# Last batch of a graph attention kernel: factor rows spread by TensorE into PSUM, five blocks accumulated together, layer norm without per-block GpSimd steps

### What is the reference?

```python
def gat_layer(x, mask, W, a_src, a_dst, bias, concat):
    xl = (x @ W).reshape(B, N, H, F)
    asrc = jnp.einsum('bnhf,hf->bnh', xl, a_src)
    adst = jnp.einsum('bnhf,hf->bnh', xl, a_dst)
    e = jax.nn.leaky_relu(asrc[:, :, None, :] + adst[:, None, :, :], 0.2)
    attn = jax.nn.softmax(jnp.where(mask[..., None], e, -1e9), axis=1)
    out = jnp.einsum('bsdh,bshf->bdhf', attn, xl)
    out = out.reshape(B, N, H * F) if concat else out.mean(axis=2)
    return out + bias
mask = (adj > 0) | jnp.eye(N, dtype=bool)[None]
h = jax.nn.elu(gat_layer(x, mask, W1, att_src1, att_dst1, b1, concat=True))
h = gat_layer(h, mask, W2, att_src2, att_dst2, b2, concat=False)
return _layernorm(x + h, axis=-1)      # eps 1e-05
```

### What was edited?

Only the last two iterations are touched. In iteration 8 the row G is no longer stored to and loaded from memory: TensorE transposes a column of `ug2`, broadcast over 128 columns, for each of the eight source tiles, and puts the row on all partitions in two PSUM banks, from which VectorE reads it. Five target blocks are accumulated together, and the eight blocks have banks of their own. VectorE makes four low parts of the values and the first two weight tiles already in iteration 7. The verdict's comparisons move ahead of the last batch's finishing. Late residuals of batch 7 get their bias on VectorE in two instructions, those of batch 6 on GpSimd one block at a time. The layer norm of the first five blocks is made as a group, with one GpSimd instruction for their deviations; blocks 5 to 7 follow one by one, each with one GpSimd instruction, and are normalised by VectorE.

```diff
--- before
+++ after
@@ -57,7 +57,8 @@
     L_FOLD2 = T
     L_CHAIN2 = 0
     L_GROW2 = 8
-    L_JUDGE = S1 + 2
+    L_JUDGE = S1
+    L_TOGETHER = 5
     L_X = (14, 16, 17, 19)
     L_ADJ = (20, 21, 22, 23)
     L_LAST_RESIDUALS = 24
@@ -65,7 +66,7 @@
     L_LOW2 = 16
     L_P2 = 3 * T
     L_CHAIN2_LAST = S1 + 4
-    L_GROW2_LAST = S1 + 5
+    L_SPREAD2_LAST = S1 + 5
 
     g1_rows = nc.dram_tensor("g1_rows", (H, N), F32).ap()
     g2_rows = nc.dram_tensor("g2_rows", (1, N), F32).ap()
@@ -79,8 +80,8 @@
 
 
         acc = [ps(f"acc{k}", [P, 512]) for k in range(4)]
-        proj_ps = ps("proj_ps", [P, 512])
-        xtr_ps = ps("xtr_ps", [P, 512])
+        pair_ps = ps("pair_ps", [P, 1024])
+        proj_ps, xtr_ps = pair_ps[:, 0:512], pair_ps[:, 512:1024]
         htr_ps = ps("htr_ps", [P, 512])
         misc_ps = ps("misc_ps", [P, 512])
 
@@ -157,6 +158,12 @@
         stats = sb("stats", [P, 4, 6])
         mv = sb("mv", [P, 4, 2])
         rstd = sb("rstd", [P, 4, 2])
+        last_rden = sb("last_rden", [P, T])
+        last_stats = sb("last_stats", [P, T, 6])
+        last_mv = sb("last_mv", [P, T, 2])
+        last_var = sb("last_var", [P, T])
+        last_rstd = sb("last_rstd", [P, T])
+        last_shift = sb("last_shift", [P, T])
 
         def one_pass(split, pass_ctx, semaphores):
 
...
@@ -310,6 +323,16 @@
 
                 return xtr_ps if n % 2 == 1 else proj_ps
 
+            def closes(i):
+
+                return isinstance(i, int) and i == B
+
+            def agg2_bank(i, d):
+
+                if closes(i):
+                    return (acc[0], acc[1], acc[2], htr_ps, misc_ps, acc[3], proj_ps, xtr_ps)[d]
+                return acc[d % 4]
+
             def mask_slot(i, s):
 
                 if first(i, 0):
@@ -335,8 +358,8 @@
 
             def blocks2(i, d):
 
-                together = not has(i)[0] and d < 4
-                return (range(4) if d == 0 else ()) if together else (d,)
+                together = closes(i) and d < L_TOGETHER
+                return (range(L_TOGETHER) if d == 0 else ()) if together else (d,)
 
             def run(engine, body):
 
@@ -380,8 +403,6 @@
 
                 def share_G2(i):
                     hold(sp, grow2_ready, i)
-                    if isinstance(i, int) and i == B:
-                        hold(sp, p2_ready, (B - 1) * T)
                     sp.dma_start(g2_rows.rearrange("a (t c) -> (a t) c", c=P), grow2).then_inc(g2_stored, 16)
                     hold(sp, g2_stored, 16 * i)
                     sp.dma_start(G2[:], g2_rows[0].partition_broadcast(P)).then_inc(G2_loaded, 16)
@@ -396,7 +417,10 @@
                     sp.dma_start(y_tile(b, d), x[b, d * P:(d + 1) * P, :]).then_inc(late_loaded[b - (B - 2)], 16)
 
                 def store_y(b, d):
-                    hold(sp, y_ready, b * T + d + 5)
+                    if closes(b + 1) and d >= L_TOGETHER:
+                        hold(sp, last_normalised, d - L_TOGETHER + 1)
+                    else:
+                        hold(sp, y_ready, b * T + d + 5)
                     sp.dma_start(out[b, d * P:(d + 1) * P, :], y_tile(b, d)).then_inc(out_stored[d % XR], 16)
 
                 def body(i, par):
@@ -431,8 +455,6 @@
                             hold(sp, g1_stored, 16 * (i + 2))
                             for q in range(2):
                                 load_G1(i + 1, q)
-                        if ends(i) and L == L_GROW2_LAST:
-                            share_G2(B)
                         if l2 and not is_late(i - 1) and L in range(L_P2 + 3, L_P2 + 3 + XR):
                             load_residual(i - 1, L - L_P2 - 3, i)
                         for s in range(AR, T):
@@ -567,7 +589,7 @@
 
                 def turn_holds():
                     pe.wait_ge(holds_ready, 1)
-                    pe.wait_ge(grow2_ready, B)
+                    pe.wait_ge(y_summed, B * T + 5)
                     nc.tensor.transpose(turned_ps[0:1, :], holds[:], ident[:]).then_inc(holds_turned, 1)
 
                 def products(dst, buf, s, d, v, v_hi, v_lo):
@@ -602,21 +624,34 @@
                     pe.wait_ge(ug2_ready, i)
                     nc.tensor.transpose(misc_ps[0:T, 2 * P:3 * P], ug2[:, 1, :], ident[:]).then_inc(grow2_turned, 1)
 
+                def spread_rows2():
+
+                    pe.wait_ge(ug2_ready, B)
+                    pe.wait_ge(v2_raw, B * T)
+                    for t in range(T):
+                        last = nc.tensor.transpose(pair_ps[:, t * P:(t + 1) * P], ug2[:, 1, t:t + 1].broadcast_to([P, P]), ident[:])
+                    last.then_inc(G2_spread, 1)
+
                 def aggregate2(i, par, blocks):
                     v, v_s = v2_buffers(i)
                     for d in blocks:
-                        if d >= 4:
+                        if closes(i):
+                            if d < 3:
+                                pe.wait_ge(y_summed, B * T + d - 3)
+                            elif d == L_TOGETHER:
+                                pe.wait_ge(y_summed, B * T)
+                            elif d > L_TOGETHER:
+                                pe.wait_ge(p2_ready, B * T)
+                        elif d >= 4:
                             pe.wait_ge(y_summed, i * T + d - 3)
-                        elif has(i)[0]:
+                        else:
                             pe.wait_ge(z0_ready, i * S1 + S1 + d - 3)
-                        else:
-                            pe.wait_ge(y_summed, i * T + d - 3)
                     for s in range(T):
                         if 0 in blocks:
                             pe.wait_ge(v2_ready, (i - 1) * T + s + 1)
                             pe.wait_ge(p2_ready, (i - 1) * T + s + 1)
                         for d in blocks:
-                            last = products(acc[d % 4][:, 0:D + 1], par, s, d, v[:, s, 0:D + 1],
+                            last = products(agg2_bank(i, d)[:, 0:D + 1], par, s, d, v[:, s, 0:D + 1],
                                             v_s[:, s, 0, 0:D + 1], v_s[:, s, 1, 0:D + 1])
                             if s == T - 1:
                                 last.then_inc(agg2_done, 1)
@@ -632,7 +667,7 @@
                             turn_amax2(i)
                         if l1 and l2 and L == L_CHAIN2 + 3:
                             spread_A2(i)
-                        if split and not l1 and l2 and L == L_JUDGE + 1:
+                        if split and closes(i) and L == S1 + 6:
                             turn_holds()
                         if l1 and l2 and L == L_GROW2:
                             turn_grow2(i)
@@ -661,8 +696,8 @@
                             turn_amax2(B)
                         if ends(i) and L == L_CHAIN2_LAST:
                             spread_A2(B)
-                        if ends(i) and L == L_GROW2_LAST:
-                            turn_grow2(B)
+                        if ends(i) and L == L_SPREAD2_LAST:
+                            spread_rows2()
 
                 def program():
                     if split:
@@ -772,6 +807,11 @@
                         nc.scalar.mul(v_s[:, :, 0, D] if split else v[:, :, D], E2[:], VSCALE)
                     dst = v_s[:, n, 0, 0:D] if split else v[:, n, 0:D]
                     nc.scalar.activation(dst, raw2[:, n, 0:D], ACT.Copy, scale=E2[:, n:n + 1]).then_inc(v2_hi, 1)
+
+                def layer_norm_last(d):
+                    act.wait_ge(last_shift_ready, 1)
+                    nc.scalar.activation(y_tile(B - 1, d), y_tile(B - 1, d), ACT.Identity, bias=last_shift[:, d:d + 1],
+                                         scale=last_rstd[:, d:d + 1]).then_inc(y_ready, 1)
 
                 def layer_norm(i, d):
                     act.wait_ge(shift_ready, (i - 1) * T + d + 5)
@@ -825,8 +865,6 @@
                                 finish_v2(B, n)
                         if l1 and l2 and L == L_GROW2 + 1:
                             copy_grow2(i)
-                        if ends(i) and L == L_GROW2_LAST + 1:
-                            copy_grow2(B)
                         if nxt and L == L_CHAIN1 + 4:
                             act.wait_ge(clamped1, 2 * (i + 2))
                             nc.scalar.activation(E1[:], aC[:], ACT.Exp).then_inc(E1_ready, 1)
@@ -841,7 +879,9 @@
                             if l2:
                                 act.wait_ge(g2_stored, 16 * i)
                             nc.scalar.copy(grow1[:], misc_ps[0:H * T, 2 * P:3 * P]).then_inc(grow1_ready, 1)
-                        if l2 and 0 <= L - S1 - 3 < T:
+                        if closes(i) and L < L_TOGETHER:
+                            layer_norm_last(L)
+                        if l2 and not closes(i) and 0 <= L - S1 - 3 < T:
                             layer_norm(i, L - S1 - 3)
                         if l1 and L in elu_slot:
                             elu_exp(i, elu_slot.index(L))
@@ -881,21 +921,31 @@
                     pool.wait_ge(res_loaded[d % XR], 16 * (2 * b + d // XR + 1))
```

(105 more changed lines are left out.)

### Where does the old version spend its time?

How to read it: one execution, slowest core, us unless ns; L and a number is a source line. 1 busy time by engine, 2 the same in 40 slices (tenths; PEclk the granted TensorE clock), 3 DMA queues, 4 the chain that set the end, 5 groups by cost and what they waited for, 6 DMA issues and landing times.

```text
span 889.4 us, 24708 instructions
## 1 busy us (share of the span) xinstructions
PE 797.2 (90%) x9409; PEld 728.8 (82%) x9409; DVE 724.1 (81%) x1588; ACT 566.5 (64%) x1781; POOL 182.7 (21%) x263
## 2 busy tenths in 40 slices
PE   3478988999999999999999999999999999969973
PEld 2377877988898988988898988988898988968753
DVE  5798659789887989879887989879897988994372
ACT  2655876876758675885758675785759675634401
POOL 0000000011620136001530036001620036161212
PEclk9869998999999999999999999999999999989987
DMA  8301340234121442334121341333224041500111
GB/s 269 119 34 55 115 143 25 79 126 143 59 86 56 136 149 63 97 126 137 62 91 56 121 162 59 103 126 133 66 85 149 9 160 59 169 1 1 36 43 47
DMA packets 45585, 83.53 MB, mean 94 GB/s; under 512 B 5584, under 2 KB 31888, under 8 KB 45456
## 3 DMA queue, kind: packets, MB, share of 16 engines
q1 hardware_dynamic: 45456, 81.84, 27.8%
HBM read 73.27 MB, written 8.55 MB: 92 GB/s over the span
## 4 chain that ended last, share of the span: by engine, by line
PE 54%; DVE 24%; ACT 9%; issue 6%; POOL 4%; DMA 2%; SPq 0%; POOLq 0%; ACTq 0%; DVEq 0%
PE acc L579 11%; PE acc L581 10%; PE acc L580 10%; DVE p L935 7%; DVE p L942 6%; PE proj_ps L545 6%; PE xtr_ps L545 5%; PE proj_ps L521 4%; PE misc_ps L521 4%; PE htr_ps L529 2%; POOL rstd L875 2%; PE xtr_ps L495 2%; DVE v L1094 2%; DVE hT L955 2%; PE acc L521 1%
## 5 line engine op out<-in xcount | busy, mean ns | idle before, releaser
L579 PE MATMUL acc<-v,p 128*128 128x129 f16 (+1 forms) x2560 | 508.1, 233 | 17.5 <-DVE p L935 10.2
L581 PE MATMUL acc<-v,p 128*128 128x129 f16 (+1 forms) x2560 | 507.6, 232 | 0.0
L580 PE MATMUL acc<-v,p 128*128 128x129 f16 (+1 forms) x2560 | 507.6, 231 | 0.0
L935 DVE SCALAR_TENSOR_TENSOR p<-G,ug,mask 128x1024 f32<-128x1024 f32 x256 | 329.2, 1288 | 1.0 <-DMA G<-g_rows 0.7
L579 PEld LDWEIGHTS acc<-v,p 128*128 128x128 f16 x2560 | 253.4, 99 | 27.3 <-issue 17.7
L580 PEld LDWEIGHTS acc<-v,p 128*128 128x128 f16 x2560 | 252.6, 99 | 14.9
L581 PEld LDWEIGHTS acc<-v,p 128*128 128x128 f16 x2560 | 251.2, 98 | 7.5
L681 ACT ACTIVATE z<-acc,rden 128x128 f32<-128x128 f32 x256 | 90.6, 365 | 67.8 <-DVE rden L947 67.6
L882 POOL TENSOR_TENSOR y<-y,bias 128x256 f32<-128x256 f32 x48 | 44.8, 938 | 429.0 <-DMA y<-in_x_dram 426.8
L529 PE MATMUL htr_ps<-ident,z 128*128 128x128 f32 x256 | 70.6, 281 | 15.8 <-ACT z L692 12.0
L755 ACT ACTIVATE raw<-raw,E 128x128 f32<-128x128 f32 x256 | 81.2, 392 | 0.0
(11 more groups left out here) (118 smaller groups left out, 1060.8 us busy)
## 6 DMA issues: line engine op xcount, KB each, us to landing
adj<-in_adj_dram SPq DMA_DIRECT2D x64, 512.0 KB, 4.8
G<-g_rows SPq DMA_DIRECT2D x40, 512.0 KB, 4.0
x_t<-in_x_dram SPq DMA_DIRECT2D x64, 128.0 KB, 2.1
y<-in_x_dram SPq DMA_DIRECT2D x48, 128.0 KB, 4.1
out_dram<-y SPq DMA_DIRECT2D x48, 128.0 KB, 1.7
raw<-in_x_dram SPq DMA_DIRECT2D x16, 128.0 KB, 3.6
out_dram<-raw SPq DMA_DIRECT2D x16, 128.0 KB, 1.7
hT<-in_L_gnn_W_dram SPq DMA_DIRECT2D x2, 256.0 KB, 2.9
```

Of the source, the lines that this page charges most:

```text
L579: nc.tensor.matmul(dst, p_hi, v_lo, start=(s == 0), stop=False)
L580: nc.tensor.matmul(dst, p_hi, v_hi, start=False, stop=False)
L581: return nc.tensor.matmul(dst, p_lo, v_hi, start=False, stop=(s == T - 1))
L935: nc.vector.scalar_tensor_tensor(out=p[:, (par + u) % 2, s, :], in0=G1[:, u % 2, :], scalar=ug1[:, par, 0, s * H + u:s * H + u + 1], in1=m ...
```

### How fast was the old version?

| | |
|---|---|
| median of 3 runs | 891.79 us (890.37 to 892.78) |
| the profiled execution | 891.18 us, span 889.4 us, granted TensorE clock 0.967 |
| PE (TensorE matmul) busy | 797.2 us (90%) |
| DVE (VectorE) busy | 724.1 us (81%) |
| ACT (ScalarE) busy | 566.5 us (64%) |
| POOL (GpSimd) busy | 182.7 us (21%) |
| chain that ended last | PE 54%, DVE 24%, ACT 9%, issue 6%, POOL 4%, DMA 2% |

### What happened to the run time?

Faster: a run takes 1.5% less time than it did.

The changed kernel takes 877.73 us (median of 4 runs, 876.43 to 878.45) against 891.08 us before: the ratio is 0.9849, with a 95% interval of 0.9825 to 0.9874, so it is faster by 13.4 us. The profiled execution took 878.45 us, with a span of 876.5 us and a granted TensorE clock of 0.977. That is outside the predicted range.

The account below looks back on a forecast made before the run. The prediction took TensorE, then a chain of small steps, to bound the last stretch, and VectorE after the change. Last tile normalised near 874.2 against 879.3 us, a gain of about 5.1, gave 886.7 us, range 884.0 to 889.6.

Parts of the forecast that it names:

- the end part: From 843.1 us to the last layer norm: last tile normalised near 874.2 us against 879.3, a gain of about 5.1 us.
- The standstill between the batches: Between the last two batches: TensorE's 6.2 us wait nearly vanishes, from about 845.4 to 845.7 us, then full clock.
- Nearly even rates of weight tiles and products: Five joint blocks: VectorE's 1.2 us a tile and 0.4 a low part against 1.65 us of products; end near 859.3.
- The costs ahead of it: Before the last batch: eight transposes add about 1.7 us on TensorE; VectorE's bias pass may delay the second projection 0.5 us.
- VectorE sets the end: After the five blocks: VectorE is free near 866 us, then three serial blocks; TensorE would be done at 867.5.
- The five blocks' sums, statistics and factors: After the five blocks' products: about 6.2 us on VectorE at 1.2 us a block, with GpSimd's power near 0.8.
- the three blocks after it: Blocks 5 to 7 at the end: serially about 2.8 us each, GpSimd's power inside each.
- The way to the other side: Last batch: PSUM weights take twice the time, blocks 5 to 7 4 us each; about 897 us; slower by over 0.3%: 0.04.

### Why was the prediction wrong?

**The main cause: a term was missing.** The kernel became 13.4 us faster, and about 7 us of it came from a stretch between 776 and 809 us, ahead of the end part, which the prediction counted from 843 us on. The kernel before made 16 bias additions to residual tiles on GpSimd in one go, from 775 to 794 us, beside the layer 1 weights and the low parts of the values on VectorE. They slowed each VectorE instruction with two tensors in SBUF: 1.66 us instead of 1.26 for a weight tile, 0.95 instead of 0.48 for a low part. VectorE was busy all the time there and paced the kernel; these differences sum to 6.2 us, and TensorE, which ran dry and came back at half clock, added 0.9 us. The change moves eight additions to VectorE (in two instructions) and spreads six of the other eight in time; two still run at 775 us. With these additions on GpSimd merely started later in the kernel before, and nothing else changed, it took 882.76 us instead of 890.91; with half of them later, 887.6; with all of them put back in the changed kernel, 883.31 instead of 877.73. The prediction took the move of the additions only as a cost, of 0.5 us on VectorE, and put at nothing what they had been costing where they were; that was the step that failed. The diff shows the move, but the prediction did not ask what the additions had been slowing.

The Trainium skill, SBUF — State Buffer, section Who interferes with whom, says that only the port pair shared by VectorE and GpSimd causes contention, and its section SBUF: two separate sides that the pair is an exclusive lock, taken by a VectorE instruction with two SBUF inputs only against a GpSimd one that reads SBUF. The traces agree in what is slowed: instructions with both tensors in SBUF by 0.4 to 0.5 us, the reciprocal (0.15 us) and the residual sum (0.48 us), which read the aggregated block in PSUM, not at all, while 16 additions took 18.7 us beside VectorE's two-tensor work and 12.1 us mostly without it. The traces do not record the lock itself.

**The standstill between the batches (right).** The prediction said that four low parts and two weight tiles made ahead would close the 6.2 us gap and keep the clock. It measured 0.30 us, and a clock of 1.00 in the five joint blocks. With the preparation put back to its old place the kernel lost 5.9 us: 4.6 us of standstill, and 15.9 us for the blocks instead of 13.8.

**Nearly even rates of weight tiles and products (right).** Between the first and the last of the five blocks' products lay 13.8 us, by 13.2 us of products at full speed; the forecast had 13.6. A weight tile read from PSUM took 1.28 us, as one from SBUF (1.26).

**The costs ahead of it (right in kind, one a little too high).** The prediction had 1.7 us for eight transposes on TensorE; they took 1.09 us. The bias pass on VectorE, which had 0.5 us, delayed the write of the hidden layer, and with it the second projection, by 0.36 us: the write began 0.39 us after its input from ScalarE was ready, against 0.03 us in the kernel before. Another 0.3 us, which the prediction did not have, was lost just ahead of the transposes, where one of the spread additions on GpSimd ran beside three small VectorE instructions on the verdict's bounds: the three took 0.60 us, not 0.30.

**VectorE sets the end (right), at a price that was too high.** The prediction said that from the five blocks on the end is set by VectorE, with GpSimd's power inside, and not by TensorE. The five blocks' sums, statistics and factors with GpSimd's power took 5.7 us after the last product, not 6.7 (its own terms, 6.2 and 0.8 us, add up to 7.0): issued back to back, a sum and a statistics instruction start 0.39 and 0.33 us apart, where the 1.2 us a block was the busy time of the same instructions one at a time. Each of the three blocks after it took 2.8 us, as forecast. So the end part gave 13.3 - 7.0 = 6.3 us by the traces, where the sum had 5.1; the group's 1.0 us is the largest part of that. With the errors of the end part alone the kernel would have taken 891.08 - 6.3 = 884.8 us, inside the predicted range of 884.0 to 889.6.

**The way to the other side (did not happen).** The prediction's way to a slower kernel was weight tiles from PSUM at twice the time (they took 1.28 us) and 4 us for each of the last blocks (they took 2.8).

**What the end part's pieces are worth.** Without the preparation ahead, the changed kernel was 7.3 us faster than the kernel before, and by the traces 7.1 us of that lay ahead of batch 6's first block. From that block to the last layer norm it took 69.97 us, against 70.12 in the kernel before. So the five joint blocks, their own banks, the grouped layer norm and the earlier verdict, less the transposes and the bias pass, were worth 0.2 us by themselves; with the preparation, the end part gives 6.3 us. How these pieces share in that was not taken apart.

### What carries over to other kernels?

When a change moves work off an engine or away in time, ask first what ran beside the old place and whether it was slower there than elsewhere: compare the duration of the same instruction in and out of that stretch (1.66 against 1.26 us here). In this kernel an addition on an otherwise idle GpSimd wasn't free where VectorE set the pace with two-tensor SBUF instructions; one wait that moved 16 of them won 8.15 us. And making the first tiles of the next stage before the last block of this one is finished can save the standstill and the slow restart after it, here 5.9 us together.

### What did the runs show of the hardware?

- The 16 late 128x256 f32 additions on GpSimd took 0.72 us at the least and 1.71 us at the most; beside them VectorE's 128x1024 weight instruction went from 1.26 to 1.66 us, the 128x256 low part from 0.48 to 0.95, and the 128x512 write from 0.68 to 1.21, nearly the same 0.4 to 0.5 us for each whatever its size.
- An addition on GpSimd that began 0.49 us into a 128x1024 weight instruction of VectorE took 1.36 us, and the weight instruction kept its 1.27 us.
- A VectorE instruction that reads its 128x1024 f32 row from two PSUM banks took 1.25 to 1.28 us, against 1.26 with the row in SBUF.
- GpSimd's power over 5 columns took 1.19 us, over one 0.54.
- After a standstill of 4.6 us TensorE restarted at half clock (1.2 GHz), with 0.21 us from product to product instead of 0.11; after one of 0.30 us it went on at 2.4 GHz.
